# Two edge passes written out, and the copies of layer 2 shared anew between VectorE and ScalarE

## The chip, the cores and the metric

The kernel runs on one core of one Trainium2 chip. The metric is the time of one execution on the device, in microseconds. Before the change the median of three runs is 7501.39 us (7501.31 to 7503.46). The engines are called as in the profile: PE (TensorE), DVE (VectorE), ACT (ScalarE), POOL (GpSimd) and SP (SyncE).

## The reference

A graph network of two layers over 12500 nodes with 96 features and 400000 edges, which are sorted by their target node.

```python
def _egnn_conv(x, src, dst, edge_attr, W_msg, W_edge, W_root, b):
    msg = x[src] @ W_msg + edge_attr @ W_edge          # one row of 96 per edge
    agg = jax.ops.segment_max(msg, dst, num_segments=x.shape[0])
    agg = jnp.where(jnp.isneginf(agg), 0.0, agg)
    return agg + x @ W_root + b

h = jnp.maximum(_layernorm(x, axis=-1), 0.0)
c1 = leaky_relu(_egnn_conv(h,  src, dst, edge_attr, W1_msg, W1_edge, W1_root, b1))
c2 = leaky_relu(_egnn_conv(c1, src, dst, edge_attr, W2_msg, W2_edge, W2_root, b2))
return x + c2
```

Everything is float32. The time lies in the two edge passes: 400000 rows are fetched by `src`, added to the edges' own term and reduced by a running maximum, once in each layer.

## The kernel before, in words

**Tiling.** Each of the 128 partitions holds 3125 consecutive edges. An edge pass cuts them into 125 chunks of T = 25 columns, so a chunk is 25 x 128 edges. Three slots (RING = 3) hold chunks in flight; three chunks in a row are called a ring here, and chunk k uses slot c = k mod 3. FULL = 41 rings and LEFT = 2 more chunks make up the pass.

**Where a column's node rows come from.** There are two ways, and a chunk uses both.

- POOL gathers the first 22 columns of a chunk (`POOL_COLUMNS`; in layer 2 the middle chunk of a ring has 21) from a table of finished messages in device memory, one indirect DMA a column (line 441). In the last two chunks of a pass it gathers all 25.
- The last 3 (or 4) columns are picked out of `feat_t`, the node features kept in SBUF with one node per column of the tile. DVE and ACT copy one column of 96 values per edge into `pick_t` (line 284), and PE multiplies them by the weights (line 610). The addresses of the copies are read eight at a time into registers (line 276); such a batch of eight is followed by its eight copies. The rows of `pick_t` are counted from 0 to 511; in a chunk DVE copies rows from `dve_from` up to `act_from`, ACT from `act_from` to 512. `dve_from` is 128 where POOL has 22 columns and 0 where it has 21. In layer 1 `act_from` is 272: DVE copies 144 rows of each chunk, ACT 240. In layer 2 it is 280: DVE copies 152, 280 and 152 rows in the chunks of a ring, ACT 232 in each.

**PE** turns the edge attributes of the next chunk (line 575), in layer 1 adds a histogram of one-hots (line 563), and fills seven groups of a chunk into four banks: the attributes' term (line 600), the gathered rows (line 603), the picked rows (line 610). A bank is filled again when DVE has taken the columns in it.

**DVE** takes the columns one after another, each by one max operation that reads the column before (line 1055). It copies its picked rows for the *next* chunk between these operations, spread evenly over the 25 columns: with n batches in a chunk, batch j stands behind column j * 25 // max(n, 25). It reads the addresses of a batch one batch ahead. In layer 1 DVE also makes one-hots (lines 1004, 1008) and adds up the histogram once a chunk (line 1047).

**ACT**, for each chunk: the penalties (line 777, waits until DVE has finished the chunk three back), its picked rows, and then the turned attributes of the next chunk out of PSUM (line 766 and on, waits for PE's turn, which PE does at the start of the chunk before).

**SP** loads indices, pick addresses and attributes and stores finished chunks, in a fixed order. **POOL** may gather a chunk when PE has used up the chunk three back, which was in the same slot (line 438 and on).

**Loops.** On each engine the edge pass writes out ring 0 and the end, and runs the rings between in a hardware loop. DVE's loop at line 1071 goes over rings 1 to 39, with ring 40 and the last two chunks written out behind it. ACT's loop at line 799 goes over rings 1 to 40. In a loop, waits and addresses that depend on the ring are computed into registers ahead of the instruction that uses them (line 88 and others, `ALU_OP` and `FUSED_REGOPS` in the profile); in written-out code they are constants. The order of each engine's work is written out by hand; there is no planner.

Of the kernel before, what the change touches and what calls it, by code (L numbers as in the profile page):

```python
# [36 lines left out]
P = 128  # L37
# [26 lines left out]
FULL, LEFT = divmod(CHUNKS, RING)  # L64
LAST = LEFT - 1
POOL_COLUMNS = [[22, 22, 22], [22, 21, 22]]
ACT_FROM = [272, 280]
PICKS = 4
FROM = T - PICKS
SCRATCH = 8192  # L70
LOADED = 8
# [19 lines left out]
def batches(first, last):  # L91


    return range(first, last, LOADED)
# [14 lines left out]

assert NP * NODES == N and NG * GT == NODES and sum(TP_BANKS) == GT and NR % 2 == 0 and NSTEPS * NR == NG  # L110
assert P * EPP == E and CHUNKS * T == EPP and LEFT > 0 and len(BANK_OF) == NQ and T % 4 == 1
assert P % LOADED == 0 and all(a % LOADED == 0 for a in ACT_FROM)


def build(nc, x, src, dst, edge_attr, w_msg, w_edge, w_root, bias, out):
    with ExitStack() as ctx:
# [9 lines left out]
        def sems(name, n):  # L126
            return [sem(f"{name}{i}") for i in range(n)]
# [113 lines left out]
        class EdgePhase:  # L241

            def __init__(s, name, layer):
                s.tg = POOL_COLUMNS[layer]
                s.act_from = ACT_FROM[layer]
                s.dve_from = [(tg - FROM) * P for tg in s.tg]
                assert all(first < s.act_from for first in s.dve_from)
                s.attr_loaded, s.ids_loaded = sems(name + "_attr_loaded", RING), sems(name + "_ids_loaded", RING)
                s.picks_loaded = sems(name + "_picks_loaded", RING)
                s.picked_by_act, s.picked_by_dve = sem(name + "_picked_by_act"), sem(name + "_picked_by_dve")  # L250
                s.gathered, s.stored = sems(name + "_gathered", RING), sems(name + "_stored", RING)
                s.last_gathered = sems(name + "_last_gathered", NQ)
                s.turned = sem(name + "_turned")
                s.copied = sem(name + "_copied")
                s.msg_ready = sem(name + "_msg_ready")
                s.columns = sem(name + "_columns")
                s.pen_ready = sem(name + "_pen_ready")
                s.seam_gathered, s.seam_maxed = sem(name + "_seam_gathered"), sem(name + "_seam_maxed")
                s.seam_stored = sem(name + "_seam_stored")
                s.last_turned, s.carried, s.carry_turned = (  # L260
                    sem(name + "_last_turned"), sem(name + "_carried"), sem(name + "_carry_turned"))
# [230 lines left out]
        def _(pe):  # L492
# [74 lines left out]
            def edge_pass(ph, layer):  # L567
                def turn_attr(i, c):

                    k = RING * i + c  # L570
                    pe.wait_ge(ph.attr_loaded[c], 16 * (i + 1))
                    wait_slot(pe, ph.copied, 3 * k)
                    for g, (t, n) in enumerate(QUADS):
                        into = turn_a if g < 4 else turn_b
                        tr = pe.transpose(into[0:n * DE, (g % 4) * P:(g % 4 + 1) * P],  # L575
                                          attr[:, c, t * DE:(t + n) * DE], ident[:, :])
                        if g in (3, NQ - 1):
                            tr.then_inc(ph.turned, 1)

                def step(i, slots=RING, last=False):  # L580
                    for c in range(slots):
                        k = RING * i + c
                        if not (last and c == LAST):
                            turn_attr(*((i, c + 1) if c + 1 < RING else (i + 1, 0)))
                        if layer == 0:
                            histogram(k)

                        pe.wait_ge(ph.copied, 3 * (k + 1))
                        one_by_one = last and c == LAST
                        tg = T if last else ph.tg[c]  # L590
                        if not one_by_one:
                            pe.wait_ge(ph.gathered[c], 16 * (ph.tg[c] * i + tg))
                        for g, (t, n) in enumerate(QUADS):
                            rest = max(0, min(n, tg - t))
                            if one_by_one and rest:
                                pe.wait_ge(ph.last_gathered[g], 16 * rest)
                            to = bank[BANK_OF[g]][:, 0:n * D]

                            wait_slot(pe, ph.columns, T * k + freed_columns(g))
                            pe.matmul(to, attr_t[0:n * DE, c, g * P:(g + 1) * P], w_blocks[layer][0:n * DE, 0:n * D],  # L600
                                      start=True, stop=False)
                            if rest:
                                mm = pe.matmul(to[:, 0:rest * D], ident[:, :], rows[:, c, t * D:(t + rest) * D],  # L603
                                               start=False, stop=(t + n <= tg))
                            for u in range(max(t, tg), t + n):
                                if u == tg:
                                    pe.wait_ge(ph.picked_by_dve, k + 1)
                                if u == FROM + ph.act_from // P:
                                    pe.wait_ge(ph.picked_by_act, k + 1)
                                mm = pe.matmul(to[:, (u - t) * D:(u - t + 1) * D],  # L610
                                               pick_t[:, c, (u - FROM) * P:(u - FROM + 1) * P], w_msgs[layer][:, :],
                                               start=False, stop=(u == t + n - 1))
                            mm.then_inc(ph.msg_ready, 1)

                turn_attr(0, 0)
                step(0)
                with pe.Fori(1, FULL) as i:
                    step(i)
                step(FULL, LEFT, last=True)
# [38 lines left out]
        def _(act):  # L658
# [102 lines left out]
            def edge_pass(ph, turned, setup=None):  # L761
                def attr_out(k, c):

                    wait_slot(act, ph.msg_ready, NQ * (k - RING + 1))
                    act.wait_ge(ph.turned, 2 * k + 1)
                    act.copy(attr_t[:, c, 0:4 * P], turn_a[:, 0:4 * P]).then_inc(ph.copied, 1)  # L766
                    act.wait_ge(ph.turned, 2 * k + 2)
                    act.copy(attr_t[:, c, 4 * P:(NQ - 1) * P], turn_b[:, 0:(NQ - 5) * P]).then_inc(ph.copied, 1)
                    act.copy(attr_t[0:DE, c, (NQ - 1) * P:NQ * P], turn_b[0:DE, (NQ - 5) * P:(NQ - 4) * P]  # L769
                             ).then_inc(ph.copied, 1)  # L770

                def step(i, slots=RING, last=False):
                    for c in range(slots):
                        k = RING * i + c

                        wait_slot(act, ph.columns, T * (k - RING + 1))
                        act.copy(pen[:, c, :], penalty[:, bass.ds(T * k, T)]).then_inc(ph.pen_ready, 1)  # L777

                        if not last:

                            wait_slot(act, ph.msg_ready, NQ * (k - RING + 1))
                            act.wait_ge(ph.picks_loaded[c], 16 * (i + 1))
                            apart(act)
                            parts = batches(ph.act_from, PICKS * P)
                            ready = [addresses(act, c, at) for at in parts[:2]]
                            for n, at in enumerate(parts):
                                ins = copies(act.copy, c, at, ready.pop(0))
                                if n + 2 < len(parts):
                                    ready.append(addresses(act, c, parts[n + 2]))
                            ins.then_inc(ph.picked_by_act, 1)  # L790
                        if not (last and c == LAST):
                            attr_out(k + 1, (c + 1) % RING)

                act.wait_ge(turned, NT * NG)
                if setup is not None:
                    setup()
                attr_out(0, 0)
                step(0)
                with act.Fori(1, FULL) as i:
                    step(i)  # L800
                step(FULL, LEFT, last=True)

            norm_pass()
# [11 lines left out]
        def _(dve):  # L815
# [178 lines left out]
            def edge_pass(ph, layer):  # L994
# [19 lines left out]

                def picks_of(c):

                    return batches(ph.dve_from[c], ph.act_from)

                def ahead_of_the_first():

# [47 lines left out]
                step(0)  # L1068
                if layer == 0:
                    dve.memset(feat_t[D:D + 1, :], 1.0).then_inc(ones_made, 1)  # L1070
                with dve.Fori(1, FULL - 1) as i:  # L1071
                    step(i)
                step(FULL - 1, picks_end=True)
                step(FULL, LEFT, last=True)
# [58 lines left out]
```

## Time and profile before

| | |
|---|---|
| median of 3 runs | 7501.39 us (7501.31 to 7503.46) |
| the profiled execution | 7504.05 us, its span 7502.1 us |
| granted TensorE clock, mean | 0.667 of full speed |
| first and last gather of layer 1 | 85.6 and 3569.2 us |
| first and last gather of layer 2 | 3733.3 and 7348.7 us |

The span is the time from the first to the last instruction that the profile holds; the rest of the execution lies around it. An engine's busy time leaves out what its sequencer does alone: register instructions, branches, loads of registers, waits. Idle time put down to "issue" is time in which an engine waited for no other engine and no transfer that the profile shows. A "q" behind an engine's name marks its sequencer or queue.

### The profile page before, as it was taken

To read this page: it belongs to the slowest core of one execution; us is meant where nothing else is said; L and a number is where in the kernel's file an instruction comes from. 1 tells how busy PE (TensorE), PEld (TensorE's weight loads), DVE (VectorE), ACT (ScalarE), POOL (GpSimd) and SP (SyncE) were. 2 spreads that over 40 slices of the span, in tenths; PEclk is the share of its full clock that TensorE was granted. 3 is DMA by queue.
4 is the path that set the end of the run, shared out by engine and by line. 5 is a ranking of instruction groups with operands and counts; after the bars stand their busy time and mean duration, and the time that the engine had idled before them with its cause. 6 is when DMAs were issued, how large, how long until landed. Compare 5 with 4: busy or idle time off the path is not lost.

```text
span 7502.1 us, 173950 instructions
## 1 busy us (share of the span) xinstructions
PE 4326.6 (58%) x13948; PEld 2802.3 (37%) x13948; DVE 5442.4 (73%) x49252; ACT 5991.1 (80%) x59198; POOL 5411.6 (72%) x5725
## 2 busy tenths in 40 slices
PE   5666666666666666666755555555555555555554
PEld 4443444444444444444633233333232333333333
DVE  6888888888888888888266666666666666666663
ACT  5888888888888888887388887788888878888880
POOL 5777777777777777777677776777777667776776
PEclk8666666666667666667566666666666666666665
DMA  3333333333333333333233333333333333333333
GB/s 109 102 96 101 103 102 95 102 102 100 96 102 102 98 97 102 100 95 106 78 95 95 93 97 93 97 94 96 95 91 91 100 90 100 91 100 91 91 100 112
DMA packets 434203, 731.39 MB, mean 97 GB/s; under 512 B 264944, under 2 KB 277828, under 8 KB 400884
## 3 DMA queue, kind: packets, MB, share of 16 engines
q1 hardware_dynamic: 241528, 423.22, 17.3%
q0 software_dynamic: 181600, 279.30, 15.2%
q10 hardware_dynamic: 9756, 17.95, 0.8%
q14 instruction: 1304, 10.68, 0.5%
q8 instruction: 15, 0.25, 0.0%
HBM read 397.99 MB, written 322.05 MB: 96 GB/s over the span
## 4 chain that ended last, share of the span: by engine, by line
DVE 58%; issue 21%; DVEq 14%; PE 3%; POOL 3%; DMA 1%; POOLq 0%; ACT 0%; SPq 0%; ACTq 0%
DVE pick_t L284 35%; DVE run L1055 18%; DVEq L276 13%; DVE hot L1008 4%; POOL node_in L473 2%; PE bank L600 1%; POOL rows L441 1%; PE bank L603 1%; DVE hot L1004 1%; DMA node_in<-run_rows,end_ids 1%; PE bank L518 1%; DVEq L88 0%; DVE hist L1047 0%; DVE feat_t L1070 0%; DVEq L1071 0%
## 5 line engine op out<-in xcount | busy, mean ns | idle before, releaser
L441 POOL DMA_INDIRECT rows<-msg_table,ids x5471 | 5183.4, 947 | 1946.5 <-issue 1630.3
L284 ACT COPY pick_t<-feat_t 96x1 f32 x58056 | 5636.1, 187 | 659.3 <-issue 634.9
L284 DVE COPY pick_t<-feat_t 96x1 f32 x41656 | 2998.1, 141 | 1190.1 <-issue 1165.9
L600 PE MATMUL bank<-w_blocks,attr_t 128*128 128x384 f32 (+1 forms) x3500 | 1953.7, 651 | 2986.4 <-DVE run L1055 2948.3
L600 PEld LDWEIGHTS bank<-w_blocks,attr_t 128*128 128x128 f32 (+1 forms) x3500 | 804.4, 261 | 3823.7 <-DVE run L1055 3488.5
L1055 DVE SCALAR_TENSOR_TENSOR run<-run,pen,bank 128x96 f32<-128x96 f32 x6250 | 1901.6, 304 | 365.4 <-PE bank L603 239.5
L603 PE MATMUL bank<-rows,ident 128*128 128x384 f32 (+1 forms) x3008 | 1508.4, 592 | 0.0
L603 PEld LDWEIGHTS bank<-rows,ident 128*128 128x128 f32 x3008 | 761.3, 253 | 623.7 <-issue 406.6
L1004 DVE TENSOR_TENSOR hot<-iota_bank,node_p 128x1125 bf16<-128x1125 f32 x375 | 462.4, 1233 | 0.0
L610 PE MATMUL bank<-w_msg,pick_t 96*128 96x96 f32 x1558 | 423.8, 408 | 0.0
L766 ACT COPY attr_t<-turn_a 128x512 f32<-128x512 f32 x250 | 145.0, 580 | 339.1 <-PE turn_a L575 338.4
L610 PEld LDWEIGHTS bank<-w_msg,pick_t 96*128 96x128 f32 x1558 | 370.7, 303 | 41.9 <-issue 41.8
L1008 DVE TENSOR_TENSOR hot<-iota_bank,node_j 128x900 bf16<-128x900 f32 x375 | 379.8, 1013 | 0.0
L563 PEld LDWEIGHTS spare_bank<-hot 128*125 128x125 bf16 x3125 | 338.3, 217 | 10.5 <-DVE hot L1008 2.8
L563 PE MATMUL spare_bank<-hot 128*125 128x100 bf16 x3125 | 330.7, 293 | 2.3 <-DVE hot L1008 2.3
L575 PE MATMUL turn_a<-ident,attr 128*128 128x128 f32 x1000 | 264.5, 420 | 2.5 <-ACT attr_t L769 1.4
L473 POOL DMA_INDIRECT node_in<-run_rows,end_ids x200 | 194.1, 970 | 66.0 <-issue 54.6
L575 PEld LDWEIGHTS turn_a<-ident,attr 128*128 128x128 f32 x1000 | 216.1, 242 | 3.9 <-issue 2.3
L575 PE MATMUL turn_b<-ident,attr 128*128 128x128 f32 x750 | 211.2, 420 | 0.0
L1047 DVE TENSOR_TENSOR hist<-hist,spare_bank 125x100 f32<-125x100 f32 x125 | 32.2, 258 | 228.8 <-issue 228.8
L777 ACT COPY pen<-penalty 128x25 f32 (+1 forms) x250 | 52.2, 209 | 158.6 <-DVE run L1055 155.9
L903 DVE TENSOR_TENSOR node_in<-node_in,bank 125x480 f32<-125x480 f32 x40 | 26.2, 654 | 199.5 <-DMA node_in<-run_rows,end_ids 199.5
(98 smaller groups left out, 1043.3 us busy)
## 6 DMA issues: line engine op xcount, KB each, us to landing
run_rows<-run SPq DMA_DIRECT2D x248, 1200.0 KB
attr<-in_edge_attr SPq DMA_DIRECT2D x250, 400.0 KB
rows<-msg_table,ids POOLq DMA_INDIRECT x5471, 2.4
msg_table<-msg_out ACTq DMA_DIRECT2D x40, 234.4 KB
out<-msg_out ACTq DMA_DIRECT2D x20, 234.4 KB
rows<-in_x SPq DMA_DIRECT2D x20, 210.0 KB
msg_out<-in_x SPq DMA_DIRECT2D x20, 210.0 KB
ids<-in_src SPq DMA_DIRECT2D x250, 12.5 KB
```

Source lines behind the costliest of these rows:

```text
L276: engine.load(registers, picks[0:1, c, at:at + LOADED])
L284: ins = copy(pick_t[:, c, at + n:at + n + 1], feat_bytes[:, bass.ds(address - feat_at, 4)].bitcast(F32))
L441: pool.indirect_dma_start(out=rows[:, c, t * D:(t + 1) * D], out_offset=None, in_=table, in_offset=bass.IndirectOffsetOnAxis(ap=ids[:, c, ...
L473: pool.indirect_dma_start(out=node_in[:, b, j * D:(j + 1) * D], out_offset=None, in_=run_rows, in_offset=bass.IndirectOffsetOnAxis(ap=end_ ...
L563: mm = pe.matmul(spare_bank[0:NP, 0:NODES], hot_p[:, t, :], hot_j[:, t, :], start=(t == 0), stop=(t == T - 1))
L575: tr = pe.transpose(into[0:n * DE, (g % 4) * P:(g % 4 + 1) * P], attr[:, c, t * DE:(t + n) * DE], ident[:, :])
L600: pe.matmul(to, attr_t[0:n * DE, c, g * P:(g + 1) * P], w_blocks[layer][0:n * DE, 0:n * D], start=True, stop=False)
L603: mm = pe.matmul(to[:, 0:rest * D], ident[:, :], rows[:, c, t * D:(t + rest) * D], start=False, stop=(t + n <= tg))
L610: mm = pe.matmul(to[:, (u - t) * D:(u - t + 1) * D], pick_t[:, c, (u - FROM) * P:(u - FROM + 1) * P], w_msgs[layer][:, :], start=False, st ...
L1004: dve.tensor_tensor(hot_p[:, first:last, :], iota_bank[:, 0:NP].unsqueeze(1).to_broadcast([P, last - first, NP]), node_p[:, bass.ds(T * k ...
L1008: ins = dve.tensor_tensor(hot_j[:, first:last, :], iota_bank[:, 0:NODES].unsqueeze(1).to_broadcast([P, last - first, NODES]), node_j[:, ba ...
L1055: dve.scalar_tensor_tensor(out=run[:, c, t * D:(t + 1) * D], in0=was, scalar=pen[:, c, t:t + 1], in1=bank[BANK_OF[g]][:, s * D:(s + 1) * D ...
```

## The change

Two things. The rings in the middle of DVE's and ACT's edge passes, in both layers, are written out by a Python loop instead of the hardware loop. And `ACT_FROM` now has a value for each chunk of a ring: in layer 1 all three stay at 272; in layer 2 they are 320, 192 and 320, so that DVE copies 192 rows in every chunk (24 batches), and ACT copies 192, 320 and 192. PE waits for ACT's copies ahead of the column in which they begin, which becomes column 23, 22 and 23 of the chunk in layer 2 (it was 23 in each). The loops of PE, POOL and SP stay.

```diff
-ACT_FROM = [272, 280]
+ACT_FROM = [[272, 272, 272], [320, 192, 320]]
...
-                                if u == FROM + ph.act_from // P:
+                                if u == FROM + ph.act_from[c] // P:
                                     pe.wait_ge(ph.picked_by_act, k + 1)
...
-                            parts = batches(ph.act_from, PICKS * P)
+                            parts = batches(ph.act_from[c], PICKS * P)
...
-                with act.Fori(1, FULL) as i:
+                for i in range(1, FULL):
                     step(i)
...
-                    return batches(ph.dve_from[c], ph.act_from)
+                    return batches(ph.dve_from[c], ph.act_from[c])
...
-                with dve.Fori(1, FULL - 1) as i:
+                for i in range(1, FULL - 1):
                     step(i)
                 step(FULL - 1, picks_end=True)
                 step(FULL, LEFT, last=True)
```

## Rows read from the trace of the kernel before

**Rows 1.** The page: span, busy time, chain, costliest groups, instruction queue.

```profile
span 7502.1 us, 173950 instructions
...
PE 4326.6 (58%) x13948; PEld 2802.3 (37%) x13948; DVE 5442.4 (73%) x49252; ACT 5991.1 (80%) x59198; POOL 5411.6 (72%) x5725
...
q14 instruction: 1304, 10.68, 0.5%
...
DVE 58%; issue 21%; DVEq 14%; PE 3%; POOL 3%; DMA 1%; POOLq 0%; ACT 0%; SPq 0%; ACTq 0%
...
L441 POOL DMA_INDIRECT rows<-msg_table,ids x5471 | 5183.4, 947 | 1946.5 <-issue 1630.3
L284 ACT COPY pick_t<-feat_t 96x1 f32 x58056 | 5636.1, 187 | 659.3 <-issue 634.9
```

**Rows 2.** POOL's gathers by layer: duration ns min/median/max, first and last start us.

```profile
L441 POOL DMA_INDIRECT rows<-msg_table,ids x2756: 939/945/4212, 85.6 to 3569.2; - x197
...
L441 POOL DMA_INDIRECT rows<-msg_table,ids x2715: 938/945/962, 3733.3 to 7348.7; - x194
```

**Rows 3.** Stretches of single rings: from:to, length, POOL busy (gathers), clock, DMA.

```profile
85.59:180.27 94.68, 74.56 (x66) 0.83 0.30 88
180.30:262.80 82.50, 62.38 (x66) 0.64 0.33 96
1486.60:1570.10 83.50, 62.39 (x67) 0.66 0.35 100
...
3814.80:3896.05 81.25, 61.44 (x65) 0.67 0.36 102
4480.85:4568.74 87.89, 61.45 (x65) 0.66 0.33 94
5534.33:5621.93 87.60, 61.45 (x65) 0.62 0.33 95
```

**Rows 4.** Waits of layer 1, then layer 2: us in total, times, longest.

```profile
POOL rows L441 <- PE bank L610: 40.0, 41, 2.0
...
POOL rows L441 <- PE bank L610: 253.5, 102, 5.5
```

**Rows 5.** The chain around 5600 us: start us, us, what.

```profile
5598.59 0.07 DVEq L1071
5598.65 3.02 issue
```

**Rows 6.** Timeline of DVE in the loop, layer 2: start us, us, instruction.

```profile
7251.59 0.30 DVE L1055 SCALAR_TENSOR_TENSOR run<-run,pen,bank 128x96 f32<-128x96 f32 x1
...
7252.57 0.30 DVE L1055 SCALAR_TENSOR_TENSOR run<-run,pen,bank 128x96 f32<-128x96 f32 x1
```

**Rows 7.** Timeline of DVE, layer 2, middle chunk of the written-out last ring.

```profile
7302.13 0.31 DVE L1055 SCALAR_TENSOR_TENSOR run<-run,pen,bank 128x96 f32<-128x96 f32 x1 [0.22 <-issue]
...
7315.33 0.30 DVE L1055 SCALAR_TENSOR_TENSOR run<-run,pen,bank 128x96 f32<-128x96 f32 x1
...
7316.24 0.30 DVE L1055 SCALAR_TENSOR_TENSOR run<-run,pen,bank 128x96 f32<-128x96 f32 x1
...
7317.22 0.30 DVE L1055 SCALAR_TENSOR_TENSOR run<-run,pen,bank 128x96 f32<-128x96 f32 x1
...
7322.54 2.19 DVE L1055 SCALAR_TENSOR_TENSOR run<-run,pen,bank 128x96 f32<-128x96 f32 x6
7326.03 2.13 DVE L1055 SCALAR_TENSOR_TENSOR run<-run,pen,bank 128x96 f32<-128x96 f32 x6 [1.30 <-PE bank L603]
```

**Rows 8.** Timeline of DVE, layer 1, histogram adds of the written-out last ring.

```profile
3486.38 0.26 DVE L1047 TENSOR_TENSOR hist<-hist,spare_bank 125x100 f32<-125x100 f32 x1 [0.73 <-issue]
...
3511.54 0.26 DVE L1047 TENSOR_TENSOR hist<-hist,spare_bank 125x100 f32<-125x100 f32 x1 [0.56 <-issue]
```

**Rows 9.** Timeline of ACT, layer 2, the starts of two chunks' attribute copies.

```profile
7263.26 0.57 ACT L766 COPY attr_t<-turn_a 128x512 f32<-128x512 f32 x1
...
7288.37 0.57 ACT L766 COPY attr_t<-turn_a 128x512 f32<-128x512 f32 x1
```

## What the change does to the time, predicted blind

> **What bounds the kernel now.** I read the page first. No engine is full: DVE 73%, ACT 80%, POOL 72% of the span, and the chain that ended last runs mostly over DVE, with 21% "issue" [rows 1]. A share under 80% does not say that POOL has room: each gather is 947 ns busy and an idle stretch of about 0.30 us follows it, put down to nothing but issue. So I timed POOL by itself. The two edge passes issue 2756 and 2715 gathers, from 85.6 to 3569.2 us and from 3733.3 to 7348.7 us [rows 2]. A ring of three chunks has 66 gathers in layer 1 and 65 in layer 2. Early in each pass a ring takes 82.50 and 81.25 us, which is 1.25 us a gather in both: POOL's own pace, with nothing in its way. Later a ring takes 83.5 us in layer 1 and 87.60 to 87.89 in layer 2 [rows 3]. The extra is waiting for PE to give back a slot of rows: 40.0 us in layer 1, 253.5 us in layer 2 [rows 4] (that count includes the usual 0.3 us ahead of each such gather). PE in turn waits for DVE to empty its banks. So DVE paces both layers, but in layer 1 POOL stands only 1.0 us a ring behind it, and in layer 2 6.4 us.
>
> **What the change removes, part 1: the branch of DVE.** Once a ring, DVE's stream shows the branch at 5598.59 and then 3.02 us of nothing before its next instruction [rows 5]. It happens 39 times a layer, and goes.
>
> The Trainium skill, "Advanced Engine Details and Errata", section Control Flow Timing, puts a compare-and-branch at about 108 ns. The row shows 3.02 us behind it. The same page, section ISA Cache, says that an engine keeps two cache lines of 256 instructions; a ring of this loop is some 750, and the page of the profile shows 10.68 MB of instructions fetched, which agrees with refetching at every turn. Read strictly, the two sections say that the branch is cheap and the refetch is what costs, and a straight program of the same length refetches too: that is rival 3 below.
>
> **Part 2: the registers.** In the loop a column with one batch of eight copies takes 0.98 us from one max operation to the next (7251.59 to 7252.57) [rows 6]. In the last ring, already written out, it takes 0.91 us, and 0.98 where the next column begins a bank (7315.33, 7316.24, 7317.22) [rows 7]. So writing out takes about 0.07 us off each of some 20 columns a chunk.
>
> **DVE after, layer 1.** The written-out chunk of the last ring, from histogram add to histogram add, takes 3511.54 - 3486.38 = 25.16 us [rows 8]. Three make 75.5 us a ring, against POOL's 82.50. DVE stops being the bound.
>
> **DVE after, layer 2.** Before, the chunks copy 152, 280 and 152 rows, 19, 35 and 19 batches. After, each has 24. The nearest measured one is the written-out chunk with 19 batches: 7326.03 - 7302.13 = 23.90 us, its last six columns running without copies at about 0.35 us each from 7322.54 on [rows 7]. Five more batches turn five columns of about 0.37 us into five of about 0.93: +2.8 us, so 26.7 us a chunk and 80.1 us a ring, against POOL's 81.25. The chunk that I extend contains one start of chunk with its slow address loads, so that is priced three times a ring. The low bound is the same sum without these slow starts (nominal 24 columns: 18 at 0.91, 5 at 0.98, the last two and the boundary about 2.3): 23.6 us, 71 a ring. The high bound is the loop's own pace: its ring was 87.7 us with 73 batches, less the branch's 3.0 and one batch of 0.9: 83.8. I take 80.1, as it comes from written-out code in the same layer. The margin to POOL is 1.15 us a ring, the thinnest step here.
>
> **ACT after.** A written-out chunk in which it waits for nobody takes 7288.37 - 7263.26 = 25.11 us for 232 rows in layer 2 [rows 9]. A copy is 5636.1 / 58056 = 97 ns [rows 1]. Layer 1, with 240 rows: 25.9 a chunk, 77.7 a ring, under 82.50. Layer 2, with 192, 320 and 192 rows: 21.2 + 33.7 + 21.2 = 76.1, under 81.25. The 33.7 us chunk alone is longer than POOL's 26 to 27. It has cover: ACT can begin on a chunk's rows once PE has turned that chunk's attributes, which PE does at the start of the chunk before, and they are needed only at PE's sixth group of the chunk itself, about two chunks later, some 50 us. The short chunks on both sides win the time back. I cost it at nothing; if that cover fails, it is rival 2. The moved rows also change which copy PE waits for: column 23 in the middle chunk, column 22 in the others, by values known ahead, no new wait.
>
> **What is late next.** With DVE and ACT under it, POOL's gathers set both passes, uninterrupted. SP's loads of indices and addresses, the stores, and PE stay in their order. PE only waits for DVE today. The gathers' pace was the same 1.25 us in both layers, with and without DVE at work on the histogram's operands, so I do not expect it to move.
>
> **The sum.** Layer 1: 2755 steps of 1.25 us are 3443.8 us; the pass took 3483.6 [rows 2]. Of the 39.8 us over, 12.2 lie in the very first ring (94.68 against 82.50) [rows 3], where the transfers are slow to start; they stay. 27.6 us go. Layer 2: 2714 steps are 3392.5 us; the pass took 3615.4; 222.9 us over, of which I keep 1. 221.9 go. What follows each pass hangs on the last gather and stays. Together 249.5 us. The profiled execution took 7504.05 us (span 7502.1, and 2 us around it), so 7254.5; the median of the runs is 2.7 us below the profiled one, so 7251.8. I forecast 7252 us.
>
> **Rivals.**
> 1. DVE stays the bound in layer 2 at the loop's pace (slow loads at every start of chunk, fetches that the short written-out rings did not show). Ring 83.8: (83.8 - 81.25) x 40 = 102 us of the gain lost, 7354 us. For it: the margin is only 1.15 us a ring. Against: the written-out 19-batch chunk. Half of that miss, a ring of 82.5, would give about 7302.
> 2. ACT becomes the bound, because the middle chunk's 33.7 us is not averaged: PE would wait in each middle chunk, and a ring would be 26.7 + 33.7 + 26.7 = 87.1 us, 5.9 x 40 = 234 us lost, 7486. For it: 320 rows in one chunk. Against: the two chunks of lead counted above.
> 3. The 3.02 us are refetching, and straight code pays them as well, once a ring. Layer 1 still fits: 75.5 + 3.0 = 78.5 under 82.50. Layer 2: 83.1, 1.9 x 40 = 74 us lost, 7326 us. Against: in the written-out chunks no idle stretch near 3 us stands.
> 4. Slower than before: straight code is fetched piece by piece and each piece stalls the engine. By the page 10.68 MB went for 173950 instructions in pieces of 8 KB (10.68 MB / 1304), so some 133 instructions each [rows 1]; a ring of DVE's has about 750 in layer 2 (576 copies, 72 address loads, 75 max operations, some waits), 5.6 pieces, and 610 in layer 1, 4.6. At 3.02 us each the rings are 97.0 and 89.4 us against 87.7 and 83.5: (9.3 + 5.9) x 40 = 608 us more, about 8110. It decides from 7.6 / 5.6 = 1.4 us a piece in layer 2. Against: the written-out chunks show stretches of 0.2 to 0.3 us of this kind, no more.
> That the loop's branch is off the path in layer 1 already is part of the forecast: nearly all of layer 1's gain is cut by POOL.
>
> **How the numbers follow.** Forecast 0.80; rival 1, whole or in part, 0.09; rival 2 0.04; rival 3 0.04; rival 4 0.03. About 0.2% (15 us) is what a measurement of this kernel can tell from no change. Faster: all but rival 4 and a sliver of rival 2, 0.96; same 0.01; slower 0.03. The low end of the range is POOL's floor, 7252, less what the first ring's slow gathers and the ends of the passes could give back, 10 us: 7242. The high end takes in a DVE ring of 82.5 in layer 2: 7305. Rivals 2 to 4 and the whole of 1 lie outside.
>
> **What would show it.** Rings of 82.5 us in layer 1 and 81.25 in layer 2 in POOL's stretches from first to last; POOL's wait for PE gone; no idle of 3 us on DVE once a ring; DVE now waiting for PE, and PE for gathers, at the starts of chunks. Wrong would be: POOL still waiting for PE in layer 2 with DVE's chunks over 27 us (rival 1), PE waiting for ACT's copies in the middle chunk (rival 2), 3 us gaps once a ring (rival 3) or several times (rival 4), or gathers no longer 1.25 us apart.

## The result, and the profile after

The changed kernel takes 7245.34 us, median of four runs (7242.05 to 7246.85), against 7501.39 us before, which is the median of four runs too: 256 us less. The ratio is 0.9657, with a 95% interval of 0.9641 to 0.9674. The forecast was 7252 us in a range of 7242 to 7305.

The page of the kernel after: span, busy time, instruction queue, and the groups that answer to [rows 1].

```profile
span 7240.1 us, 165804 instructions
...
PE 4017.1 (55%) x13948; PEld 2687.8 (37%) x13948; DVE 5390.4 (74%) x48924; ACT 6003.5 (83%) x59526; POOL 5402.2 (75%) x5725
...
q14 instruction: 973, 7.97, 0.4%
...
L441 POOL DMA_INDIRECT rows<-msg_table,ids x5471 | 5174.2, 946 | 1695.9 <-issue 1680.5
L284 ACT COPY pick_t<-feat_t 96x1 f32 x58384 | 5659.1, 187 | 583.6 <-issue 564.4
L284 DVE COPY pick_t<-feat_t 96x1 f32 x41328 | 2981.9, 141 | 818.9 <-issue 459.0
```

The busy times of DVE, ACT and POOL moved by at most 52 us; what went is their idle time. PE's fell from 4326.6 to 4017.1 us with as many matmuls. That is not the cause of the gain: written out with the old shares, below, PE is busy 4204.2 us and the time is the same. POOL shows 75%, and yet it is the bound. Its gathers by layer (duration ns min/median/max, first and last start), which answer to [rows 2]:

```profile
L441 POOL DMA_INDIRECT rows<-msg_table,ids x2756: 940/944/4212, 86.6 to 3537.7; - x197
...
L441 POOL DMA_INDIRECT rows<-msg_table,ids x2715: 940/944/961, 3698.1 to 7086.4; - x194
```

Layer 1 went from 3483.6 to 3451.1 us and layer 2 from 3615.4 to 3388.3, together 259.6 us less. Single rings of each layer, and POOL's waits for PE in layer 2, which answer to [rows 3] and [rows 4]:

```profile
3229.27:3311.66 82.39, 62.27 (x66) 0.69 0.37 101
5321.20:5402.34 81.14, 61.33 (x65) 0.67 0.37 102
```

```profile
POOL rows L441 <- PE bank L603: 1.5, 5, 0.3
```

The rings of both layers are now POOL's own pace, 1.248 us a gather. The 253.5 us in which POOL waited for PE in layer 2 are down to 1.5, five times the usual 0.3. Who waits now shows in the waits after, first layer 1, then layer 2 (us in total, times, longest):

```profile
PE bank L600 <- DMA rows<-msg_table,ids: 535.9, 109, 17.1
...
PE bank L600 <- DMA rows<-msg_table,ids: 1096.0, 112, 29.9
```

PE waits for gathered rows at nearly every chunk (in layer 2 before, 3 times), and DVE in turn for PE at the start of each chunk. DVE's timeline after, layer 2, starts of three chunks in a row:

```profile
5353.00 0.32 DVE L1055 SCALAR_TENSOR_TENSOR run<-run,pen,bank 128x96 f32<-128x96 f32 x1 [3.60 <-PE bank L603]
...
5379.20 0.31 DVE L1055 SCALAR_TENSOR_TENSOR run<-run,pen,bank 128x96 f32<-128x96 f32 x1 [2.66 <-PE bank L603]
...
5406.81 0.31 DVE L1055 SCALAR_TENSOR_TENSOR run<-run,pen,bank 128x96 f32<-128x96 f32 x1 [3.40 <-PE bank L603]
```

### The profile page after: what moved, and what is told of

The parts are those of the page before. It is cut to its first block and busy times, and to the rows that moved or that the text cites. A ratio compares the mean times of both kernels' runs of the same rounds, so it can differ in the third digit from the quotient of the medians.

```text
span 7240.1 us, 165804 instructions
## 1 busy us (share of the span) xinstructions
PE 4017.1 (55%) x13948; PEld 2687.8 (37%) x13948; DVE 5390.4 (74%) x48924; ACT 6003.5 (83%) x59526; POOL 5402.2 (75%) x5725
## 5 line engine op out<-in xcount | busy, mean ns | idle before, releaser
L600 PE MATMUL bank<-w_blocks,attr_t 128*128 128x384 f32 (+1 forms) x3500 | 1827.8, 613 | 3033.0 <-DMA rows<-msg_table,ids 1631.9
L603 PE MATMUL bank<-rows,ident 128*128 128x384 f32 (+1 forms) x3008 | 1410.2, 557 | 0.0
L603 PEld LDWEIGHTS bank<-rows,ident 128*128 128x128 f32 x3008 | 721.8, 240 | 581.0 <-issue 329.6
L610 PE MATMUL bank<-w_msg,pick_t 96*128 96x96 f32 x1558 | 377.1, 370 | 0.0
L610 PEld LDWEIGHTS bank<-w_msg,pick_t 96*128 96x128 f32 x1558 | 321.9, 266 | 38.6 <-issue 34.2
L529 PE MATMUL bank<-w_root,feat_t 97*125 97x96 f32 x400 | 100.3, 436 | 78.8 <-DVE node_in L903 78.8
L575 PEld LDWEIGHTS turn_b<-ident,attr 128*128 128x128 f32 x750 | 138.5, 197 | 0.0
```

Source lines behind the costliest of these rows:

```text
L610: mm = pe.matmul(to[:, (u - t) * D:(u - t + 1) * D], pick_t[:, c, (u - FROM) * P:(u - FROM + 1) * P], w_msgs[layer][:, :], start=False, st ...
```

## The experiments

The questions were three. Which part of the change brought the gain? How far under POOL do DVE and ACT really stand? And is POOL's count of gathers all that is left?

Theory A, from the prediction: DVE's branch and register work held the rings over POOL's floor. Theory B: the chunk of 35 batches held the ring of layer 2. Theory C: ACT's loop was on the path as well.

### The shares alone

```diff
-                for i in range(1, FULL):
+                with act.Fori(1, FULL) as i:
...
-                for i in range(1, FULL - 1):
+                with dve.Fori(1, FULL - 1) as i:
```

> The shares of the changed kernel (DVE 192 rows in every chunk of layer 2), with both hardware loops kept as before. Theory A (POOL's 1.25 us a gather is the floor, and DVE stood above it by its branch of 3.0 us a ring and its register work): DVE's ring in layer 2 falls only by one batch, 87.7 to about 86.8 us, layer 1 stays at 83.5: 7501 - 35 = 7466 us, between 7440 and 7475. Theory B (the uneven chunk of 35 batches was what held the ring back, and the even shares freed it): most of the 256 us come from here, below 7380 us, rings of layer 2 near 82.

Measured: 7333.11 us (7331.82 to 7333.89), ratio 0.9772 (0.9757 to 0.9787): 171 us less than the kernel before. A allowed 35 and was wrong. B wanted most of the 256 us, a time under 7380 and rings near 82: the time is as B had it, the ring is 1.3 us over. The next experiment tells whether B's reason holds. Rings of layer 1 and layer 2, and DVE's start of a ring, here and then in the kernel before:

```profile
1756.74:1840.25 83.51, 62.40 (x66) 0.75 0.37 100
5367.82:5451.12 83.30, 61.44 (x66) 0.66 0.37 100
```

```profile
5520.40 0.31 DVE L1055 SCALAR_TENSOR_TENSOR run<-run,pen,bank 128x96 f32<-128x96 f32 x1 [4.61 <-PE bank L603]
...
5603.45 0.31 DVE L1055 SCALAR_TENSOR_TENSOR run<-run,pen,bank 128x96 f32<-128x96 f32 x1 [4.64 <-PE bank L603]
```

Layer 1 is as before. The branch is still there: 4.6 us idle once a ring. The view puts it down to PE, but the second line is the stretch of the kernel before in which [rows 5] has the branch and the 3.02 us behind it. Yet layer 2's ring fell from 87.7 to 83.3 us, not to 86.8. The even shares are worth 4.4 us a ring by themselves. I had counted one batch less, 0.9. Medians over the rings of DVE's columns show what I left out: a second batch in a column costs 0.88 us (1.86 against 0.98), a batch in an empty column 0.63 (0.98 against 0.35). The old shares had ten double columns and twelve empty ones a ring, the new ones none and three: 10 x 0.88 - 9 x 0.63 = 3.1 us. The rest, some 1.3 us, fits the boundaries of the chunks: from a chunk's last max operation to the next chunk's first, the three medians of a ring add up to 8.3 us before and 6.4 here.

### Written out, with the old shares

```diff
-ACT_FROM = [[272, 272, 272], [320, 192, 320]]
+ACT_FROM = [[272, 272, 272], [280, 280, 280]]
```

> Both passes written out, with the old shares of layer 2 (DVE 152, 280, 152 rows, ACT 232). Theory A: DVE's ring in layer 2 is about 34 + 23.9 + 23.9 = 82 us by the written-out chunks of the kernel before, just above POOL's 81.1, so some 0.7 us x 41 = 30 us over the changed kernel: 7275 us, between 7245 and 7310. Theory B: the uneven chunk keeps the ring above 85 us and the time is over 7400 us.

Measured: 7256.04 us (7248.12 to 7259.98), inside A's range and far under B's 7400. One ring of layer 2, DVE's starts of chunks in it, and PE's waits for gathers in that layer:

```profile
5324.06:5405.22 81.16, 61.33 (x65) 0.64 0.37 101
```

```profile
5362.44 0.31 DVE L1055 SCALAR_TENSOR_TENSOR run<-run,pen,bank 128x96 f32<-128x96 f32 x1 [1.14 <-PE bank L603]
...
5397.59 0.31 DVE L1055 SCALAR_TENSOR_TENSOR run<-run,pen,bank 128x96 f32<-128x96 f32 x1 [0.23 <-issue]
...
5420.64 0.31 DVE L1055 SCALAR_TENSOR_TENSOR run<-run,pen,bank 128x96 f32<-128x96 f32 x1 [1.14 <-PE bank L603]
```

```profile
PE bank L600 <- DMA rows<-msg_table,ids: 58.4, 8, 29.9
```

The chunks still differ, 35.15 and 23.05 us, and POOL does not wait: the slots between them carry the difference. B falls. Written out, the ring stands on POOL's floor with either shares. But with the old ones DVE has no room under it: its ring has a median of 81.4 us, and PE waited for gathers 8 times in the layer, where it did 112 times in the changed kernel. It remained to compare the two on one chip in one set of runs:

> The changed kernel itself, beside e6 to e8 on one chip, so that it can be set against e2 (both written out, old shares) and e3 (only DVE written out). If the shares are worth something once DVE is written out, it is 3 us or more under e6. If both stand on POOL's floor, the two agree within 3 us, and what moves a run between 7242 and 7260 us is POOL's pace in that execution (1.2484 or 1.2505 us a gather, times 5471 gathers: 11 us), not the kernel.

> Both passes written out, old shares, a second time. Floor theory: within 3 us of e5, with a chunk order of 35, 23 and 23 us on DVE that sums to 81.4 us a ring and never makes POOL wait. Shares theory: 3 to 20 us over e5.

Measured: 7257.9 us (7257.19 to 7259.91) with the new shares and 7258.68 us (7254.78 to 7260.18) with the old. Once the loops are written out, the new shares bring nothing that can be measured. What they bring is room between DVE and POOL, of which the experiments below show the size.

### Only DVE written out

```diff
-                for i in range(1, FULL):
+                with act.Fori(1, FULL) as i:
```

> The changed kernel with ACT's hardware loop put back; DVE stays written out. Theory A: ACT's ring with its own branch gap is near 80 us in both layers (77.7 + 3 in layer 1, 76.1 + 3 to 4 in layer 2), still under POOL's 82.4 and 81.1: no change, 7245 us within 10. Theory C (ACT's loop was on the path as well): over 7280 us, with PE waiting for ACT or POOL waiting for PE.

Measured: 7258.32 us (7256.99 to 7260.31). That is 3 us above the expected range, and the same as the 7257.9 us of the changed kernel in the runs above, which was measured on another chip. In both profiles a gather takes 947 ns, and what this does to the time stands in the last section. POOL waited for PE 2.7 us in layer 2. C, which wanted over 7280 us, falls: writing out ACT's pass brings nothing that shows.

### Two gathers fewer, to see the next bound

POOL skips two columns in each of the first 123 chunks. Their node term is left out of the sum.

```diff
+SKIP = 2
...
-                        for t in range(T if last else ph.tg[c]):
+                        for t in range(T if last else ph.tg[c] - SKIP):
...
-                            rest = max(0, min(n, tg - t))
+                            rest = max(0, min(n, (T if last else tg - SKIP) - t))
```

> The changed kernel with two gathers fewer in each of the first 123 chunks of a pass (the node term of two columns a chunk is left out of the sum, and PE multiplies two columns less): POOL's ring is 60 and 59 gathers, 75 and 73.7 us. Theory A: POOL lets go and the next bound shows: in layer 1 ACT at 77.7 or DVE at 75.5 us a ring, in layer 2 DVE at about 80.1: 7245 - 4.7 x 41 - 1 x 41 = 7010 us, between 6950 and 7060. If instead something else stood at the same height as POOL (stores, transfers, PE), the rings stay at 82.4 and 81.1 and the time at 7245. If the time falls with POOL's work in full, 7.5 us a ring in both layers, it is 6640.

Measured: 6799.57 us (6798.42 to 6802.4), well under the expected 7010 and outside its range of 6950 to 7060. Rings of layer 1 and layer 2:

```profile
1646.32:1723.68 77.36, 56.74 (x60) 0.70 0.38 104
4986.14:5061.78 75.64, 55.77 (x60) 0.64 0.39 105
```

POOL alone would need 75.0 and 73.8 us, so something else holds these rings. In layer 1 it is DVE: in a stretch of 2000 us it waited for another engine 3 times, for ACT and 1.7 us in all, and PE waited for DVE alone. In layer 2 DVE and ACT stand at about one height: PE waited for ACT's copies 18 times in a stretch of 2000 us. Layer 2's waits between 4500 and 6500 us, and DVE's timeline around a start of chunk:

```profile
PEld bank L611 <- ACT pick_t L285: 52.9, 18, 6.9
```

```profile
5071.38 0.30 DVE L1056 SCALAR_TENSOR_TENSOR run<-run,pen,bank 128x96 f32<-128x96 f32 x1
5072.03 0.32 DVE L1056 SCALAR_TENSOR_TENSOR run<-run,pen,bank 128x96 f32<-128x96 f32 x1 [0.35 <-DVE run L1056]
5072.70 0.57 DVE L285 COPY pick_t<-feat_t 96x1 f32 x8 [0.35 <-issue]
5073.19 0.30 DVE L1056 SCALAR_TENSOR_TENSOR run<-run,pen,bank 128x96 f32<-128x96 f32 x1
5074.75 0.57 DVE L285 COPY pick_t<-feat_t 96x1 f32 x8 [1.25 <-issue]
```

So a free chunk of DVE with 24 batches takes at most 25.2 us, not 26.7. The reader sees why at the boundary: from one chunk's last max operation to the next chunk's first there are 0.65 us. In the chunk from which I extrapolated, [rows 7], DVE sat idle 1.30 us there for PE. PE has two columns less to multiply in this kernel, which could shorten the boundary too. But with the shares alone, where PE's work is whole, it is 0.74 us:

```profile
5461.65 0.30 DVE L1055 SCALAR_TENSOR_TENSOR run<-run,pen,bank 128x96 f32<-128x96 f32 x1
5462.39 0.31 DVE L1055 SCALAR_TENSOR_TENSOR run<-run,pen,bank 128x96 f32<-128x96 f32 x1 [0.43 <-DVE run L1055]
```

So it is the copies: after six columns without them in a row DVE is ahead of PE's refilling of the banks; with copies in nearly all columns it does not get there early. The run with the old shares written out agrees: 1.14 us of waiting for PE behind the chunk with six empty columns, no wait for PE behind the chunk with 35 batches.

### 216 rows on DVE

```diff
-ACT_FROM = [[272, 272, 272], [320, 192, 320]]
+ACT_FROM = [[272, 272, 272], [344, 216, 344]]
```

> The changed kernel with DVE copying 216 rows (27 batches) in every chunk of layer 2 and ACT 24 fewer. With DVE's free ring at 75.8 us (e4) and three more batches a chunk, of which one fills the empty column (0.6 us) and two are second ones in a column (0.88 us): 75.8 + 3 x 2.3 = 82.8 us, plus what a chunk start costs more; 1.6 us over POOL's 81.2: 7250 + 65 = 7315 us, between 7280 and 7350. If the blind estimate of 80.1 us for 24 batches had been right instead: 87.1 us a ring, 7490 us.

Measured: 7299.32 us (7298.16 to 7302.4), inside the expected range and 41 us over the changed kernel in the same set. One ring of layer 2, POOL's waits in that layer, and its gathers (first and last start):

```profile
5329.16:5412.10 82.94, 61.32 (x65) 0.62 0.37 99
```

```profile
POOL rows L441 <- PE bank L610: 60.6, 44, 2.3
...
L441 POOL DMA_INDIRECT rows<-msg_table,ids x2715: 938/944/961, 3699.0 to 7140.8; - x194
```

Three more batches a chunk are 7.3 us more a ring (82.94 against 75.64). Of these, 5.4 us disappear between DVE's free ring and POOL, and the rest shows in the ring, 1.8 us over 81.14. That confirms the size of the margin from the other side. In the whole layer it is 53.5 us (3441.8 against 3388.3, with gathers of 944 ns in both), not the 72 that 40 such rings make: up to 4700 us, 12 rings into the layer, POOL did not wait for PE more than the usual 0.3 us.

### Sixteen addresses to a load

The edit is made on the kernel with two gathers fewer, so the same node terms are left out.

```diff
-LOADED = 8
+LOADED = 16
...
-    return [n for n in range(len(parts)) if n * T // max(len(parts), T) == t]
+    return [n for n in range(len(parts)) if n * T // max(len(parts), 1) == t]
```

> The kernel of e4 (two gathers fewer a chunk, node term of two columns left out) with 16 addresses to a load instead of 8, batches spread over all 25 columns. DVE's copies wait for the end of each address load; a column with a batch takes 0.91 us, of which 0.2 is that wait. Half as many loads: 0.1 us less per 8 copies, 12 batches of 16 a chunk, so 2.4 us a chunk if a load of 16 takes the same 0.59 us: 75.8 to about 69 us for DVE's ring in layer 2, 77.5 to 73 in layer 1; but ACT, whose copies set its own pace, holds the ring near 75 in both: 6800 - 1 x 41 - 2 x 41 = 6680 us, between 6600 and 6800. If the load takes twice as long with 16, nothing is gained.

Measured: 8302.42 us (8302.09 to 8303.45), 1500 us *more* than with loads of eight. The address loads (duration ns min/median/max), with sixteen addresses and then, on DVE, with eight; and DVE's timeline in layer 2:

```profile
L277 ACTq TENSOR_LOAD <-picks x3649: 1002/1020/3449, 124.5 to 8097.0; - x193
L277 DVEq TENSOR_LOAD <-picks x2583: 1094/1099/3585, 122.9 to 8117.8; - x199
...
L277 DVEq TENSOR_LOAD <-picks x5166: 591/594/2076, 121.4 to 6610.7; - x199
```

```profile
5006.85 1.06 DVE L285 COPY pick_t<-feat_t 96x1 f32 x16 [3.10 <-issue]
5007.83 0.65 DVE L1056 SCALAR_TENSOR_TENSOR run<-run,pen,bank 128x96 f32<-128x96 f32 x2
5009.33 1.06 DVE L285 COPY pick_t<-feat_t 96x1 f32 x16 [0.84 <-issue]
5010.31 0.72 DVE L1056 SCALAR_TENSOR_TENSOR run<-run,pen,bank 128x96 f32<-128x96 f32 x2
5011.89 0.21 DVE L285 COPY pick_t<-feat_t 96x1 f32 x2 [0.86 <-issue]
```

A load of 16 takes 1.10 us on DVE where one of 8 takes 0.59: 0.09 us and 0.063 us for each address. Little is saved by size, and the longer stall is no longer covered. What was queued before a load of 8 covers about half a microsecond of it; a load of 16 comes behind a column without copies, some 0.3 us of it is covered, and DVE sits idle 0.84 us ahead of a batch. I had forecast a gain if a load of 16 costs no more than one of 8, and no change if it takes twice as long. It takes nearly twice as long, and the mistake was the "no change": what counts is the part of a load that nothing covers. DVE's ring in layer 2 went from 75.7 to 99.5 us (medians).

### Fewer gathers at the end of each pass

The last two chunks of a pass gather all 25 columns. In the first kernel the last but one takes its last columns from the copies, as all earlier chunks do; in the second both do.

```diff
-                        for t in range(T if last else ph.tg[c]):
+                        for t in range(T if (last and c == LAST) else ph.tg[c]):
...
-                        parts = [] if last or (picks_end and c == RING - 1) else picks_of(nxt)
+                        parts = [] if last else picks_of(nxt)
```

> The changed kernel a third time, beside e10 and e11 on one chip, as their yardstick: 7258 us if POOL's pace is the slower of the two seen (1.2505 us a gather), 7245 us if the faster (1.2484).

> The changed kernel, but the last chunk but one of each pass takes its last three columns from DVE's and ACT's copies too, instead of gathering all 25. Floor theory: POOL issues 3 gathers fewer a pass, and DVE and ACT have room for the copies: 6 x 1.25 = 7.5 us less than e9, within 3 us. If the ends of the passes hang on something else than POOL's count, nothing changes.

> As e10, and the very last chunk too: 6 gathers fewer in layer 1, 7 in layer 2, 16.3 us less of POOL. But the last gather is now followed by more of DVE, which reaches the last chunk only when the copies of the chunk before are done: the 6 to 8 us from the last gather to the last max operation grow by about 5 us a pass. So 3 to 16 us less than e9, likely 6, and no clear gain over e10.

Measured, in one set of runs: 7244.89 us for the changed kernel (7243.82 to 7245.84), 7237.07 us with chunk 123 (7235.02 to 7238.35), 7242.01 us with both (7239.77 to 7243.8). Six gathers fewer are 7.8 us less, against 7.5 expected: the time goes with POOL's count, one for one. With both chunks it is 2.9 us less than the changed kernel, just under the expected 3 to 16, though POOL has 13 gathers fewer. DVE comes late at the end. DVE's max operations of layer 2 and POOL's gathers for the changed kernel, and then for the one with both chunks (first and last start):

```profile
L1055 DVE SCALAR_TENSOR_TENSOR run<-run,pen,bank x3125: 293/300/316, 3730.5 to 7094.5; 128x96 f32<-128x96 f32 x196
...
L441 POOL DMA_INDIRECT rows<-msg_table,ids x2715: 940/944/962, 3698.4 to 7086.7; - x194
```

```profile
L1055 DVE SCALAR_TENSOR_TENSOR run<-run,pen,bank x3125: 294/300/316, 3728.6 to 7087.7; 128x96 f32<-128x96 f32 x196
...
L441 POOL DMA_INDIRECT rows<-msg_table,ids x2708: 938/944/961, 3696.5 to 7076.3; - x194
```

From POOL's last gather to DVE's last max operation it was 7.8 us and is 11.4. From the last gather of layer 1 to the first of layer 2 it was 161.1 us and is 166.8. The version with chunk 123 alone is the fastest of all, ratio to the kernel before 0.9644 (0.9631 to 0.9657).

## Why the prediction was right, and which of its terms were not

**POOL is the floor of both layers.** Right. Rings of 82.4 and 81.14 us after, POOL's waits for PE gone, and six gathers fewer are 7.8 us less.

**The sum.** Right in its parts: POOL's time over its own pace (1.250 us a gather before, 1.2484 after) fell from 39.8 to 11.8 us in layer 1 (27.6 were to go) and from 222.9 to 0.1 in layer 2 (221.9). The 7 us between 7252 and 7245 are the pace: 1.2484 us a gather in the profiled execution against 1.250 in the rings that I read, times 5469 steps, is 8.7 us. The prediction held that this pace would not move and had no term for it. In another set of runs the same kernel took 7257.9 us, 6 over the forecast; on which side of 7252 a set falls was chance.

**DVE's free ring in layer 2.** Mis-sized. I put 80.1 us; it is 75.7 at most. The term that failed is the boundary of the chunk: I carried over 1.3 us of waiting for PE, and a slow start, from a chunk that ended in six columns without copies, into one that has copies nearly to its end. It did no harm, since POOL stands above either number, but I called this step the thinnest, at 1.15 us a ring, where the margin is 5.4.

**DVE's free ring in layer 1.** Mis-sized the other way: 75.5 by one chunk, 77.4 measured over whole rings without POOL. The one chunk at the end of the pass missed what others have: with two gathers fewer, the first address load of a chunk in layer 1 takes 1.1 to 1.3 us (medians), where the others take 0.6. The margin is 5.0 us, not 7.

**The price of the old shares.** Wrong. My high bound took the loop's ring less the branch and one batch. The shares alone were worth 4.4 us a ring, five times what I gave them, because double columns cost more than empty ones save and because empty columns in a row end in a wait for PE. Without the writing out they bring 171 us of the 256; with it, nothing. The two parts of the change overlap almost wholly, and the floor hides it.

**The registers.** Right. In layer 2 a column with one batch has a median of 0.98 us in both kernels with loops and of 0.91 written out with the old shares.

**ACT.** Right that it costs nothing: with its loop put back the time is the same. In layer 2 the copies of 320 rows in one chunk never made POOL wait. They stand at DVE's height, though, as the 18 waits in the experiment show. One line of the prediction has the columns the wrong way round: PE waits for ACT's copies ahead of column 22 in the middle chunk and of column 23 in the others. Nothing in the sum rests on it.

**The branch.** Its idle time went, as [rows 5] had it, and straight code did not pay it elsewhere: with two gathers fewer DVE's ring in layer 2 takes 75.7 us, under the forecast 80.1 and with no idle stretch near 3 us in it. So rivals 3 and 4 fell. The instruction itself is short (duration ns min/median/max in the trace before), and the packets of instructions follow the turns of the loops. The last two lines are the shares alone and only DVE written out:

```profile
L1071 DVEq COMPARE_BRANCH  x78: 60/68/74, 309.9 to 7265.5; - x78
...
q14 instruction: 1343, 11.00, 0.5%
...
q14 instruction: 1137, 9.31, 0.4%
```

With the 158 turns of DVE's and ACT's loops there are 1304 packets (before) or 1343 (the shares alone), with ACT's 80 turns 1137, with none 973. The kernel after has 8146 instructions fewer than the one before, which account for some 61 packets at 133 to a packet; the other 270 are 1.7 for each turn, and the same sum gives about 2 for the other two kernels. So a turn of these loops fetches nearly two packets more than its instructions fill. That fits a branch which throws away what was fetched ahead; no run shows what the packets held, nor why 1304 and 1343 differ with 173950 instructions each. That refetching is what costs, the prediction had inferred from a branch time and a cache size. The Trainium skill, "Advanced Engine Details and Errata", section Control Flow Timing, puts a compare-and-branch at about 108 ns. The trace has it at 60 to 74 ns, and the 3.02 us of [rows 5] are what came behind it, in a loop of 841 instructions a turn in layer 2 with the sequencer's own (750 is the written-out ring).

## What to carry to other kernels

An engine that is 75% busy can be the bound: divide a clean stretch by the count of its instructions, and if the quotient is the same wherever nobody holds it back, that is its floor. Do this for every engine before pricing an edit, for a floor just below today's bound cuts the gain, and makes two parts of one change that each lower the same engine worth together hardly more than the better one. Where small work is spread between the steps of a chain, spread it so that no step gets two pieces and none stays empty, and take the price of a boundary only from a chunk that ends as the new one will.

## What the runs showed of the hardware

One kernel has more than one time. The changed kernel gave 7245.3, 7257.9 and 7244.9 us in three sets, each within 5 us. It is POOL's pace, the same in both layers of an execution. The gathers of layer 2 in the set of 7257.9 us:

```profile
L441 POOL DMA_INDIRECT rows<-msg_table,ids x2715: 941/947/962, 3707.3 to 7102.4; - x194
```

That is 1.2510 us a step, with 947 ns for a gather, against 1.2485 and 944 ns in the set of 7244.9 us; times 5469 steps, 13.7 us, and 13.0 were measured. What sets it stays open. Neither the kernel nor the chip does so alone. On one chip, in one set, the kernel written out with the old shares was profiled at 7248.12 us and the one with only DVE written out at 7256.99, and their gathers of layer 2 differ in the same way:

```profile
L441 POOL DMA_INDIRECT rows<-msg_table,ids x2715: 939/944/961, 3700.9 to 7089.2; - x194
...
L441 POOL DMA_INDIRECT rows<-msg_table,ids x2715: 941/947/962, 3705.8 to 7099.9; - x194
```

The five executions of the former went from 7248.12 to 7259.98 us. A comparison of two kernels on this floor that is finer than 14 us has to look at the gathers' duration in both profiles first.

An address load costs 0.09 us and 0.063 us per address on DVE. With two gathers fewer, the second and third load of a chunk in layer 2 are slower, with medians of 1.8 and 1.0 us: the idle stretch of 1.25 us at 5074.75 above is one. I did not test by itself what slows them.
